# FFN weight scales expanded in pairs of pieces by row-tiled one-hot matmuls, with one multiply for a pair

### What is the reference?

```python
w = (qw[:, None, :] >> shifts[None, :, None] & MAXQ).reshape(-1, qweight.shape[1])
z = ((qz[:, :, None] >> shifts[None, None, :] & MAXQ) + 1).reshape(qzeros.shape[0], -1)
W = (w - z[g_idx]) * scales[g_idx]        # gate, up: 1024 x 2752, 8 groups; down: 2752 x 1024, 21 groups
h = jax.nn.silu(xf @ Wg) * (xf @ Wu)
x = x + h @ Wd
```

### Which lines change?

Two pieces, the two column halves of the same rows and bit position, become one item. The scale table is laid out four times over the partitions, 24 rows (three parts of 8 groups) at each multiple of 32, twice for the down projection with 63 rows at 0 and 64. An `expand` is now two matmuls, each contracting 24 (down: 63) rows at its own partition offset and writing its own PSUM bank, where it was one of 96 rows; one `tensor_tensor` multiplies both. The one-hot tables grow from 96 to 128 columns, are built by two comparisons in place of three, and lie in another region; GpSimd's split works on 128 partitions and about half the columns. The schedule counts in pairs: `EARLY` stays 8, now pairs of down tiles, and the rate of interleaving is 7 pairs to 8 steps where it was 3 pieces to 2 steps.

```diff
+        at_hot3 = ca3.at
...
-        s3 = cc5(2 * INTER).rearrange("p (m n) -> p m n", m=2)
+        s3 = cc5(2 * IH).rearrange("p (m n) -> p m n", m=2)
...
-        hot3 = ox.rearrange("p h t -> p (h t)").bitcast(BF16)[:, 0:n_tables * 96]
+        hot3 = Carve(region_a, at_hot3 * 2)(n_tables * P)
...
+        spread_of, level = sb("spread_of", [P, 96], F32), column(4)
...
-        PIECE_ITEMS = [(jp + 4 * hi, m, q, jh) for m in range(2) for jp in range(4) for hi in range(2)
-                       for q in range(3) for jh in range(2)]
+        PAIR_ITEMS = [(jp + 4 * hi, m, q) for m in range(2) for jp in range(4) for hi in range(2) for q in range(3)]
         DOWN_ITEMS = [(jp + 4 * hi, rb) for jp in range(4) for rb in range(3) for hi in range(2)]
-        NP, NI = len(PIECE_ITEMS), len(PIECE_ITEMS) + ND
...
+        NP, NI = len(PAIR_ITEMS), len(PAIR_ITEMS) + ND // 2
...
+        NW = 2 * NF
...
-        LEAD, EARLY = 4, 8
+        LEAD, EARLY = 2, 8
...
-            g, o = (LAST + i % NW // 4) % NF, i % 4 * 512
-            return ring[:, g, o:o + 512]
...
+            g, o = (LAST + i % NW // 2) % NF, i % 2 * 1024
+            return ring[:, g, o:o + 1024].rearrange("p (h n) -> p h n", h=2)
...
+        UP_FREE, GATE_LEFT = 36, 39
 
         def expand_bank(i):
-            return 6 + i % 2 if UP_FREE <= i < GATE_LEFT or i % 4 < 2 else i % 4 - 2 + (3 if i >= GATE_LEFT else 0)
+            return 6 if UP_FREE <= i < GATE_LEFT or i % 2 == 0 else (3 if i >= GATE_LEFT else 0)
...
+                             (own[:], "own"), (iota[:], "iota"), (gT[:], "g_rows"), (spread_of[:], "spread_of"),
+                             (level, "level")):
...
-            parts = [(src, c, min(NS, width - c)) for src, width in (("s3_gu", 2 * INTER), ("s3_d", OWN))
+            parts = [(src, c, min(NS, width - c)) for src, width in (("s3_gu", 2 * IH), ("s3_d", OWN))
...
-                step(G.tensor_scalar(dst[0:96], f[0:96], 1.0, None, ALU.mult))
-                step(G.tensor_tensor(rest[0:96], f[0:96], dst[0:96], ALU.subtract))
-                step.mark(G.tensor_scalar(dst[32:64], rest[32:64], 1.0, None, ALU.mult))
-                step(G.tensor_scalar(dst[64:96], rest[64:96], 1.0, None, ALU.mult))
-                step(G.tensor_tensor(rest[64:96], rest[64:96], dst[64:96], ALU.subtract))
-                step(G.tensor_scalar(dst[64:96], rest[64:96], 1.0, None, ALU.mult))
+                d = int(src == "s3_d")
+                second, third = level[:, d:d + 1], level[:, 2 + d:3 + d]
+                step(G.tensor_scalar(dst, f, second, None, ALU.mult))
+                step(G.tensor_tensor(rest, f, dst, ALU.subtract))
+                step(G.tensor_scalar(dst, rest, third, None, ALU.mult))
+                step(G.tensor_tensor(rest, rest, dst, ALU.subtract))
+                step(G.tensor_scalar(dst, rest, 1.0, None, ALU.mult))
...
-                    ins = M.matmul(bank(6 + i % 2)[0:96, t * P:(t + 1) * P], hot3[:, table * 96:(table + 1) * 96],
+                    ins = M.matmul(bank(6 + i % 2)[:, t * P:(t + 1) * P], hot3[:, table * P:(table + 1) * P],
...
-                if i < NP:
-                    j, m, _, _ = PIECE_ITEMS[i]
-                    c, w = piece_cols(i)
-                    rows, lhs, rhs = P, hot[0:96, (m * PACK + j) * P:(m * PACK + j + 1) * P], s3[0:96, m, c]
-                else:
-                    t, rows, _, _ = down_tile(i - NP)
-                    w, lhs, rhs = OWN, hotd[0:96, t * P:t * P + rows], s3d[0:96, :]
-                M.matmul(bank(expand_bank(i))[0:rows, 0:w], lhs, rhs, start=True, stop=True, skip_group_check=True
-                         ).then_inc(scale_spread, 1)
+                for h in range(2):
+                    if i < NP:
+                        j, m, q = PAIR_ITEMS[i]
+                        (q0, w), r = PIECES[q], slice(64 * (i % 2) + 32 * h, 64 * (i % 2) + 32 * h + 3 * GROUPS[0])
+                        rows, lhs, rhs = P, hot[r, (m * PACK + j) * P:(m * PACK + j + 1) * P], s3[r, m, q0:q0 + w]
+                    else:
+                        t, rows, _, _ = down_tile(2 * (i - NP) + h)
+                        r = slice(64 * h, 64 * h + 3 * GROUPS[1])
+                        w, lhs, rhs = OWN, hotd[r, t * P:t * P + rows], s3d[r, :]
+                    ins = M.matmul(bank(expand_bank(i) + h)[0:rows, 0:w], lhs, rhs, start=True, stop=True,
+                                   skip_group_check=True)
+                ins.then_inc(scale_spread, 1)
...
-                for i in range(4 * (c - 8), 4 * (c - 7)):
+                for i in range(2 * (c - 8), 2 * (c - 7)):
...
-            for i in range(NW - 4, NW):
+            for i in range(NW - 2, NW):
...
-            for t in range(NP // 2):
...
+            for t in range(NP):
...
+                while expanded < min(NP + EARLY, max(NW + 7 * t // 8, t + LEAD)):
...
-                M.wait_ge(weight_made, 2 * t + 2)
-                if t == NP // 4:
+                M.wait_ge(weight_made, t + 1)
+                if t == NP // 2:
...
-                for i in (2 * t, 2 * t + 1):
-                    j, m, q, jh = PIECE_ITEMS[i]
-                    _, w = piece_cols(i)
-                    ins = M.matmul(gu_bank(m, q)[half(jh), 0:w], xT[:, j, :], w_slot(i)[:, 0:w], start=(j == 0),
+                j, m, q = PAIR_ITEMS[t]
+                _, w = PIECES[q]
+                for jh in range(2):
+                    ins = M.matmul(gu_bank(m, q)[half(jh), 0:w], xT[:, j, :], w_slot(t)[:, jh, 0:w], start=(j == 0),
                                    stop=(j == PACK - 1), skip_group_check=True)
...
-            for i in range(expanded, NP + EARLY + 2):
+            for i in range(expanded, NP + EARLY + 1):
...
-            for i in range(NP + EARLY + 2, NP + EARLY + 4):
-                expand(i)
-            expanded = NP + EARLY + 4
+            expand(NP + EARLY + 1)
+            expanded = NP + EARLY + 2
...
-                while expanded < min(NI, NP + u + LEAD):
+                while expanded < min(NI, NP + u // 2 + LEAD):
...
-            tables = hot3.rearrange("p (c k g) -> p c k g", c=n_tables, k=3)
-            for k in range(3):
-                group_of_row(tables[:, :, k, :], 32).then_inc(hot3_set, 1)
+            for t0, t1, n, c0 in ((0, 2 * PACK, 32, 0), (2 * PACK, n_tables, 64, 32)):
+                shape = [P, t1 - t0, P // n, n]
+                V.tensor_tensor(hot3[:, t0 * P:t1 * P].rearrange("p (c k g) -> p c k g", c=t1 - t0, g=n),
+                                gTf[:, t0:t1].unsqueeze(2).unsqueeze(3).to_broadcast(shape),
+                                spread_of[:, c0:c0 + n].unsqueeze(1).unsqueeze(1).to_broadcast(shape), ALU.is_equal
+                                ).then_inc(hot3_set, 1)
...
-                    j, m, q, jh = PIECE_ITEMS[i]
-                    k, (c, w), rows = i // 12, piece_cols(i), P
...
-                    fresh = i % 12 < 6 and jh == 0
...
+                    j, m, q = PAIR_ITEMS[i]
+                    k, (q0, w), rows = i // 6, PIECES[q], P
+                    buf, b, fresh = codes[k % 2], k % 2, i % 6 < 3
...
+                    code = buf.bitcast(I16).rearrange("p (h n e) -> p h n e", h=2, e=2)[:, :, q0:q0 + w, j // 4]
...
-                    j, rb = DOWN_ITEMS[i - NP]
-                    k, rows, c, w = (i - NP) // 2, RB[rb][1], slice(0, OWN), OWN
-                    buf, fresh, b = codes_d[k % 2][0:rows], (i - NP) % 2 == 0, 2 + k % 2
+                    k = i - NP
+                    rb, w = k % 3, OWN
+                    rows = RB[rb][1]
+                    j, buf, b, fresh = k // 3, codes_d[k % 2][0:rows], 2 + k % 2, True
...
+                    code = buf.bitcast(I16).rearrange("p (n e) -> p e n", e=2)
...
                 elif i - NW < NP:
-                    V.wait_ge(gu_used, (i - NW) // 2 + 1)
+                    V.wait_ge(gu_used, i - NW + 1)
                 V.wait_ge(scale_spread, i + 1)
-                code = buf.bitcast(I16).rearrange("p (n e) -> p n e", e=2)[:, c, j // 4]
-                V.tensor_tensor(w_slot(i)[0:rows, 0:w], code, bank(expand_bank(i))[0:rows, 0:w], ALU.mult
+                V.tensor_tensor(w_slot(i)[0:rows, :, 0:w], code, ps[0:rows, expand_bank(i):expand_bank(i) + 2, 0:w], ALU.mult
...
-            make(NW - 8)
+            make(NW - 4)
...
-            make(3)
+            make(1)
...
-            make(2)
+            make(1)
...
-            make(2)
+            make(1)
...
-def thrice(s):
...
+def spread(s, tall, halves_of):
+
+    groups = s.shape[0]
+    out = np.zeros((P, s.shape[1] // halves_of), s.dtype)
+    for r in range(P // tall):
+        cols = s.reshape(groups, halves_of, -1)[:, r % halves_of]
+        for part in range(3):
+            out[tall * r + groups * part:tall * r + groups * (part + 1)] = cols
     return out
...
-        "s3_gu": c(np.concatenate([thrice(permuted(f["L1_ffn_gate_scales"])), thrice(permuted(f["L1_ffn_up_scales"]))], 1)),
```

(98 more changed lines are left out.)

### What does the profiler show before the change?

One profiled execution on the slowest core, in us unless ns is written; L12 is line 12 of the kernel. 1 busy time (PEld: TensorE's weight loads), 2 busy tenths in 40 slices (PEclk: granted clock), 3 DMA queues, 4 the chain that ended last, 5 costly groups with the idle time before them and its releaser, 6 DMA issues.

```text
span 506.6 us, 7256 instructions; the slowest of 8 cores (500.7 to 506.6 us)
## 1 busy us (share of the span) xinstructions
PE 463.5 (91%) x2957; PEld 217.5 (43%) x2957; DVE 280.8 (55%) x516; ACT 128.3 (25%) x253; POOL 125.0 (25%) x162
## 2 busy tenths in 40 slices
PE   2598999999999999999999979998879889999997
PEld 1363746736444345555566523333322242222262
DVE  2578255486331436655555321047717988787756
ACT  3384123312021244644444401121110010010000
POOL 0000000000046988888888700000000000000000
PEclk9799999999999999999999979999999989999999
DMA  8999999065389999965555769999999700000000
GB/s 233 332 336 329 340 330 315 16 204 213 105 278 316 312 321 340 362 208 187 188 181 175 258 197 309 334 343 347 343 349 339 259 1 0 1 0 2 0 1 10
DMA packets 18035, 110.35 MB, mean 218 GB/s; under 512 B 3331, under 2 KB 3763, under 8 KB 5563
## 3 DMA queue, kind: packets, MB, share of 16 engines
q1 hardware_dynamic: 16819, 104.77, 60.9%
q0 software_dynamic: 1184, 5.13, 3.5%
HBM read 109.76 MB, written 0.13 MB: 217 GB/s over the span
## 4 chain that ended last, share of the span: by engine, by line
PE 70%; DMA 17%; DVE 9%; ACT 1%; issue 1%; SPq 1%; DVEq 0%
PE ps L183 20%; DMA ring<-in_stream 17%; PE ps L975 8%; PE ps L310 8%; PE ps L313 7%; PE ps L821 5%; PE ps L919 5%; PE ps L743 3%; PE ps L811 3%; PE ps L1007 2%; DVE ring L1323 1%; DVE region_a L297 1%; PE ps L958 1%; PE ps L763 1%; DVE region_a L1274 1%
## 5 line engine op out<-in xcount | busy, mean ns | idle before, releaser
L183 PE MATMUL ps<-ring,xT 128*64 128x512 f32 (+1 forms) x480 | 107.2, 592 | 3.5 <-DMA ring<-in_stream 2.4
L1507 DVE TENSOR_TENSOR ring<-region_a,ps 128x459 f32<-128x459 int16 (+1 forms) x96 | 56.6, 629 | 26.1 <-PE ps L919 25.2
L310 PE MATMUL ps<-region_a 128*128 128x256 bf16 x384 | 47.2, 282 | 17.0 <-DVE region_a L297 15.0
L183 PEld LDWEIGHTS ps<-ring,xT 128*64 128x64 f32 x480 | 33.5, 139 | 61.8 <-issue 52.4
L310 PEld LDWEIGHTS ps<-region_a 128*128 128x128 bf16 x384 | 38.1, 101 | 26.6 <-DVE region_a L297 15.5
L975 PE MATMUL ps<-ring,xT 128*64 128x459 f32 (+1 forms) x192 | 47.3, 573 | 0.0
L313 PE MATMUL ps<-region_a 128*128 128x512 bf16 x192 | 45.6, 385 | 0.0
L571 POOL DMA_DIRECT2D stage<-in_s_gu x20 | 11.2, 560 | 128.8 <-DVE x L1362 123.5
L183 PE MATMUL ps<-ring,region_b 128*64 128x512 f32 x128 | 31.0, 605 | 7.0 <-DMA ring<-in_stream 6.8
L1152 ACT CAST region_a<-ps 128x512 bf16<-128x512 f32 (+1 forms) x48 | 21.4, 483 | 45.5 <-PE ps L811 45.5
L183 PE MATMUL ps<-ring,region_a 128*64 128x512 f32 x128 | 30.8, 604 | 0.0
(11 more groups left out here) (203 smaller groups left out, 587.4 us busy)
## 6 DMA issues: line engine op xcount, KB each, us to landing
ring<-in_stream SPq DMA_DIRECT2D x96, 1024.0 KB, 16.5
region_a<-in_qw POOLq DMA_DIRECT2D x1, 2752.0 KB, 14.1
stage<-in_s_gu POOLq DMA_DIRECT2D x19, 108.0 KB, 5.8
ring<-in_stream SPq DMA_DIRECT2D x4, 512.0 KB, 6.9
region_b<-in_qd SPq DMA_DIRECT2D x1, 512.0 KB
x<-in_x SPq DMA_DIRECT2D x1, 256.0 KB, 11.0
region_c<-in_bias SPq DMA_DIRECT2D x1, 256.0 KB
region_b<-in_qd SPq DMA_DIRECT2D x1, 176.0 KB
```

The costliest lines, as they stand in the source:

```text
L183: ins = M.matmul(out[half(h), 0:n], lhs(c * kts + k), w[:, k, h * n:(h + 1) * n], start=(first and k == 0), stop=(last and k == kts - 1), ...
L310: ins = M.matmul(out[:, hh * 256:(hh + 1) * 256], wkv[w][:, k, head * P:(head + 1) * P], ctxT[a_][:, c % 2, k, :], start=(f and hh == 0), ...
L1507: V.tensor_tensor(w_slot(i)[0:rows, 0:w], code, bank(expand_bank(i))[0:rows, 0:w], ALU.mult).then_inc(weight_made, 1)
```

### How long did it take before?

| what | before |
|---|---|
| times, three runs | 512.23, 512.95, 517.83 us |
| median | 512.95 us |
| the profiled execution: span of its slowest core (core 4) | 506.6 us |
| the profiled execution's own time | not listed beside the three |
| spans of the eight cores | 500.7 to 506.6 us |
| busy: PE, DVE, ACT, POOL | 463.5, 280.8, 128.3, 125.0 us |
| chain that ended last, by engine | PE 70%, DMA 17%, DVE 9% |

### What was predicted before the run?

TensorE was taken to bound the stretch from 413 to 480 us, with VectorE limiting the gain. The terms -4.5 - 3 - 1.5 + 1.6 sum to -7.4 us, giving 505.5 us, range 500.5 to 511.5.

### Faster or slower?

Run time went down by 1.4%.

The changed kernel takes 504.31 us (median of four runs, 503.25 to 505.32). The measured ratio to the kernel before is 0.9856, 95% interval 0.983 to 0.988, which is 7.4 us less of 512.95, with 6 to 9 in the interval. The two medians, 512.95 and 504.31, lie 8.6 us apart; a fourth run of the kernel before took 521.82 us.

The account below looks back on a forecast made before the run.

Parts of the forecast that it names:

- The stretch of gate and up: From 413 to 480 us, overlapping expansions at 0.30 us a pair save 6.6 us, of which VectorE's load leaves 4.5.
- The cheaper multiply as VectorE's relief: VectorE's multiply in gate and up: 1.09 ns a column and 0.13 us fixed, so 1.13 us a pair.
- The tail: At the end of the kernel, two pairs left to expand in place of twelve pieces of 0.32 us: 3 us less.
- Ahead of the stretch: Before gate and up, fewer expansions around the last weight chunks and the layer norm: 1.5 us less.
- The longer comparisons: Building one-hot tables, 5120 elements instead of 3840 take 6.7 us instead of 5.05 while TensorE waits: 1.6 us more.
- The way to a slower kernel: In gate and up, expansions run successively at 0.49 us and TensorE awaits each multiply: about 518 us; chance of slower 0.09.

### Why was the prediction right?

The forecast was 505.5 us, the kernel took 504.31. The main cause of the gain is that the two one-hot matmuls of a pair, on separate rows of TensorE's array and in separate PSUM banks, run at the same time: 0.30 us a pair where two in a row took 0.49. With both put back on the same rows and all else kept, the stretch from the first gate and up product to the small matmuls on the hidden rows takes 72.3 us; it takes 65.9 with the change and took 71.0 before. So the overlap is worth 6.4 us of that stretch, and without it the stretch gains nothing. The Trainium skill, in "TensorEngine Tiling (Array Packing)", Key Properties, says that different tiles can load weights and multiply in parallel; the 0.30 against 0.49 us agrees.

Term by term:

- *The stretch of gate and up, -4.5 us* (6.6 from the overlap, cut because VectorE needs about as long): right, -5.2 measured. The reason for the cut is in the chain of waits too, which three times, for 4.6 to 4.8 us each, leaves TensorE for a run of multiplies and unpacks. VectorE is busy 59.0 us of the stretch and TensorE 64.2, so the two are indeed close (66.5 us in all on core 4).
- *The cheaper multiply as VectorE's relief*: 1.11 us for a pair, 1.13 forecast. With two multiplies again the time from the last layer norm to the end grows by 0.8 us (95.0 us in the mean of two cores, where the change has 93.6 to 94.9 over its eight), so merging them is at most a small part.
- *The tail, -3 us* (from the small matmuls on the hidden rows to the end, where two pairs are left to expand instead of twelve pieces): -3.9 measured. With only four pairs of down tiles expanded ahead, the tail takes 21.2 us, with eight 18.3; the stretch ahead gains back 1.1. So moving those pairs is worth 1.8 us net. The forecast missed that the last two pairs are still expanded late, so that the last products come 3 us later, behind their multiplies.
- *Ahead of the stretch, -1.5 us* (fewer expansions around the last weight chunks and the layer norm): this step failed, and with the wrong sign. From the last layer norm to the first product the kernel takes 10.0 us instead of 8.4. The forecast counted shorter expansions and overlooked what a buffer of two pieces does: TensorE stands 1.05 us for a whole pair's multiply, just after it had idled in the layer norm, and its granted clock is still 0.50 (1.2 GHz) at 420 us on core 4, 1.3 us behind the first product. The first eight products take 2.92 us there, later ones 1.69. With those two expansions put behind the next small sums the kernel needs 8.2 us to the first product. Around the last weight chunks nothing was gained: that part takes 111.3 us instead of 110.8, and its chain of waits is for 65% the weight stream.
- *The longer comparisons, +1.6 us* (for building the one-hot tables, while TensorE waits): +1.84 measured, but by another way than forecast. They take 6.1 us, not 6.7, and TensorE's wait grew by 1.0 us; on five of eight cores the clock fell to half behind it, so that eight products took 3.40 us instead of 1.94. The part of the kernel from the fourth to the fifth layer norm has two figures for that reason, 155.3 and some 156.9 us, where it had one, 154.46. With the comparisons cut to 3072 elements all cores show 153.15 and the products 1.94. On how many cores the clock falls differs from execution to execution: in another one with the same wait of 2.19 us it fell on none.
- *The way to a slower kernel*, expansions one after another and a wait for each multiply: the first half did not come true; the second did in part, and is in the terms above.

That the total came out this well is partly luck. The terms forecast as -7.4 us measure -5.0 in the traces: the stretch and the tail gained 1.6 us more than forecast, and the part ahead of them lost 2.2 us where 1.5 were to be gained. The Trainium skill, "TensorE: Matmul & The Clock Gate", Part 1, says that the throttled state is the default and activity releases it; the granted clock of 0.50 and 0.51 behind TensorE's idle times in the layer norm and at the tables agrees.

What stays open: the stretches add up to -5.0 us over the cores of the two profiled executions, the spans of their slowest cores differ by 3.1 us, and the timed runs by 7.4 (the measured ratio is 0.9856). At least in part this lies in the executions: the profiled one of the kernel before took an estimated 508.4 us (its span and the 1.8 us by which whole times exceed spans), less than each of its timed runs, 512.23 us and more. The parts that wait on the weight stream also differ by up to 3.7 us between the cores of one execution. What made the timed runs slower than the profiled one was not tried.

### What carries over to other kernels?

Short contractions (24 or 63 rows here) that come in pairs can share the array if they lie on separate partitions; on the same partitions two took 0.49 us instead of 0.30. They wrote separate PSUM banks in every run here, so whether that is needed is not shown. Look first in the chain whether TensorE really is last there, and what the engine that empties the banks needs for each pair. When two items become one, every buffer handed over between engines becomes twice as coarse: look for the places where one engine stands for a whole item, above all right after it had been idle. The half clock behind the wait lengthened TensorE's work by more than the wait in both places here: by 1.5 us in eight products behind 1.0 us of longer waiting, and by 2.5 us in the small sums (3.1 us instead of 1.8) and the first eight products (2.9 instead of 1.7) behind a wait of 1.05 us. Not all of it reaches the end: with the second wait cut to half the kernel gained 1.2 us from the layer norm on. A stretch between two fixed instructions, read on each core, showed the 6.4 us of the overlap where whole times, set by cores with a lower clock, could not.

### What did the runs show of the hardware?

- Row-tiled matmuls overlap fully here: two of 24 rows by 459 columns take 0.30 us in the chain, as long as a single one of 96 rows, and the alternation with products of 64 output columns costs no more than it did (0.30 and 0.92 us both before and after). On the same rows two take 0.49 us.
- After the layer norm TensorE kept half its clock from about 411 to an estimated 421 us, though it was busy 7.5 of the 9 us from 411 to 420; it had transposes, a wait of 1.05 us and small sums in that time. Before the change, with work from 408 us on that did not pause behind the transposes, it had the full clock back by 412 us.
- A wait only 1 us longer (2.2 instead of 1.16 us) can make the difference between full and half clock behind it, and not on every core of the same execution: with 1.16 us no core of eight fell, with 2.19 us 23 of 48 in six executions, and with hardly any (0.06 us, fewer tables built) no core of eight.
